# Three layers' normalisation and the outer products moved from ScalarE to GpSimd in a four-layer graph-attention stack

### What does this kernel compute?

```python
h = jnp.maximum(_layernorm(x), 0.0)      # at the head of every layer
# layers 0 and 3: additive attention
e = (Wh @ a1)[:, :, None] + (Wh @ a2)[:, None, :]     # Wh: h through W
alpha = softmax(where(adj > 0, leaky_relu(e, 0.2), -1e9))
x = x + alpha @ Wh                                    # layer 0: elu(alpha @ Wh)
# layer 1: 8 heads, q, k, v of h
w = softmax(where(adj == 0, -inf, q @ k.T / sqrt(32)))
x = x + concat(w @ v) @ Wo.T + bo
# layer 2: one edge score for each of four edge types
e_c = leaky_relu((h * a_c) @ h.T, 0.2)
x = x + softmax(where(adj == c + 1, e_c, -9e15)) @ h
```

### What does the change do?

For layers 0, 1 and 3 the normalised rows are written by GpSimd as an affine step (factor times input plus offset), without the rectifier; the rectifier is applied by ScalarE as it copies the turned rows to `hT`. Layer 2 keeps its rectified rows on ScalarE. The first outer product of layers 0 and 3 is written by GpSimd and no longer by ScalarE. All orders are laid out anew: among others the turning and gathering of layer 2 goes over into the next pass, the first scores of layer 1 move from stage 0 to stage 1, ScalarE's list begins at another point of the loop, and `load_adj` moves to the stage of `load_x`. The lists of TensorE, VectorE and ScalarE are cut here to a few lines each.

```diff
 PE_ORDER = [
...
-    (1, "edge_rest"), (1, "edge_turn", 2), (1, "edge_turn", 0), (1, "edge_turn", 3), (1, "edge_turn", 1), (0, "v", 0),
-    (1, "edge_gather", 1), (1, "edge_gather", 3), (1, "edge_gather", 0), (1, "edge_gather", 2), (0, "scores", 0, 1, 0),
-    (0, "qk", 2), (0, "scores", 0, 3, 0), (0, "v", 1), (0, "probs_turn", 0, 1, 0), (0, "scores", 0, 2, 0),
-    (0, "scores", 0, 0, 0), (1, "turn", 3, 1), (1, "turn", 3, 0),
+    (2, "edge_turn", 2), (2, "edge_turn", 1), (2, "edge_turn", 0), (2, "edge_turn", 3), (1, "qk", 3),
+    (2, "edge_gather", 3), (1, "scores", 0, 1, 1), (1, "scores", 0, 1, 0), (1, "scores", 0, 0, 0), (2, "edge_gather", 2),
...
+    (0, "gather", 0, 2), (0, "gather", 0, 3), (0, "gather", 0, 1), (1, "census"), (1, "turn", 2, 1), (1, "turn", 2, 0),
+    (0, "gather", 0, 0), (1, "edge", 3), (1, "edge", 2), (1, "edge", 1), (1, "edge", 0), (0, "turn", 1, 0),
+    (0, "turn", 1, 1), (1, "edge_rest"), (0, "qk", 1), (0, "qk", 0), (0, "qk", 2), (0, "v", 0), (0, "v", 1),
 ]
...
 ACT_ORDER = [
-    (1, "hi", 1), (2, "edge_exp", 2), (2, "edge_exp", 0), (2, "edge_exp", 3), (2, "edge_exp", 1), (1, "hi", 0),
...
+    (2, "elu_parts", 0), (2, "turn_copy", 1, 0), (2, "turn_copy", 1, 1), (3, "edge_rest"), (2, "hi", 1), (2, "hi", 0),
+    (3, "edge_exp", 1), (3, "edge_exp", 2), (3, "edge_exp", 3), (3, "edge_exp", 0), (3, "edge_copy_odd", 1), (2, "hi", 2),
...
+    (1, "elu_parts", 2), (1, "elu_parts", 3), (2, "relu", 2), (1, "elu_parts", 1), (2, "turn_copy", 2, 1),
+    (2, "turn_copy", 2, 0), (2, "edge_scale"),
 ]
...
 POOL_ORDER = [
-    (4, "rstd", 2), (3, "rstd", 1), (3, "add_bias"), (2, "rstd", 0), (2, "convert"), (4, "rstd", 3), (3, "edge_clear"),
+    (2, "rstd", 0), (2, "affine", 0), (3, "add_bias"), (4, "rstd", 3), (4, "affine", 3), (2, "convert"),
+    (4, "outer", 3, 0), (4, "outer", 3, 2), (4, "outer", 3, 1), (4, "outer", 3, 3), (2, "outer", 0, 3),
+    (2, "outer", 0, 2), (3, "edge_clear"), (2, "outer", 0, 0), (2, "outer", 0, 1), (3, "rstd", 2), (2, "rstd", 1),
+    (2, "affine", 1),
 ]
 
 SP_ORDER = [
-    (1, "load_x"), (2, "part", 0), (2, "stack", 0), (0, "load_adj"), (4, "store"), (2, "part", 1), (2, "stack", 1),
+    (1, "load_adj"), (4, "store"), (1, "load_x"), (2, "part", 0), (2, "stack", 0), (2, "part", 1), (2, "stack", 1),
 ]
...
+                    if name == "affine":
+
+                        l, = args
+                        i, x = half_of(l), layer_input(l)
+                        moved = turned[l + 1].count(pool, graph - 1) if l == 0 else None
+                        ready = rstd_ready[l].count(pool, graph)
+                        pool.wait_ge(consts_chain, 2)
+                        pool.wait_ge(rstd_ready[l].sem, ready)
+                        if l == 0 and (not isinstance(graph, int) or graph > 0):
+                            pool.wait_ge(turned[1].sem, moved)
+                        for t in range(NT):
+                            last = nc.gpsimd.tensor_scalar(hs[i][:, t], x[:, t], rstd[:, l, t:t + 1], norm_bias[:, l, t:t + 1],
+                                                           ALU.mult, ALU.add)
+                        last.then_inc(normalized[l].sem, 1)
+                    if name == "outer":
+                        l, j = args
+                        i = half_of(l)
+                        read = gathered[l].count(pool, graph - 1)
+                        ready = exps_ready[l].count(pool, graph)
+                        pool.wait_ge(consts_chain, 2)
+                        pool.wait_ge(exps_ready[l].sem, ready)
+                        if outer_ready[l].first(("outer", l, j)) and (not isinstance(graph, int) or graph > 0):
+                            pool.wait_ge(gathered[l].sem, read)
+                        nc.gpsimd.tensor_scalar(gat_pT[i][:, j], z_lo[i][:, :], bcol[:, i, j:j + 1], None,
+                                                ALU.mult).then_inc(outer_ready[l].sem, 1)
                     if name == "convert":
                         masks_ready.wait(pool, graph - 1)
                         adjc_copied.wait(pool, graph - 1)
@@ -665,7 +691,7 @@
                                                 adj_in[:, :, :].rearrange("p t n -> p (t n)"),
                                                 5.0, -1.0, ALU.min, ALU.max).then_inc(converted.sem, 1)
                     if name == "add_bias":
-                        relu_done[1].wait(pool, graph)
+                        normalized[1].wait(pool, graph)
                         nc.gpsimd.tensor_tensor(xs[0][:, :, :], xs[0][:, :, :],
                                                 bo_bc[:, :].unsqueeze(1).to_broadcast([P, NT, D]),
                                                 ALU.add).then_inc(bias_added.sem, 1)
@@ -694,13 +720,12 @@
                     if name == "relu":
                         l, = args
                         i, x = half_of(l), layer_input(l)
-                        if l in (0, 2):
-                            turned[l + 1].wait(act, graph - 1)
+                        turned[3].wait(act, graph - 1)
                         rstd_ready[l].wait(act, graph)
                         for t in range(NT):
                             last = nc.scalar.activation(hs[i][:, t], x[:, t], ACT.Relu, bias=norm_bias[:, l, t:t + 1],
                                                         scale=rstd[:, l, t:t + 1])
-                        last.then_inc(relu_done[l].sem, 1)
+                        last.then_inc(normalized[l].sem, 1)
                     if name == "turn_copy":
                         l, k = args
                         if l == 0:
@@ -709,7 +734,8 @@
                         if l == 2:
                             projected[3].wait(act, graph - 1)
                         turned[l].wait(act, graph, ("turn", l, k))
-                        nc.scalar.copy(hT[half_of(l)][:, k], banks[bank_of["turn", l, k]][:, :]).then_inc(turn_copied[l].sem, 1)
+                        nc.scalar.activation(hT[half_of(l)][:, k], banks[bank_of["turn", l, k]][:, :],
+                                             ACT.Copy if l == 2 else ACT.Relu).then_inc(turn_copied[l].sem, 1)
                     if name == "copy_features":
                         l, t = args
                         if features_copied[l].first(("copy_features", l, t)):
@@ -735,14 +761,6 @@
                         nc.scalar.activation(z_hi[i][:, :], z_hi[i][:, :], ACT.Exp, scale=SLOPE - 1.0)
                         nc.scalar.activation(z_lo[i][:, :], z_lo[i][:, :], ACT.Exp,
                                              scale=1.0 - SLOPE).then_inc(exps_ready[l].sem, 1)
-                    if name == "outer":
-                        l, j = args
-                        i = half_of(l)
-                        if outer_ready[l].first(("outer", l, j)):
-                            gathered[l].wait(act, graph - 1)
-                            exps_ready[l].wait(act, graph)
-                        nc.scalar.activation(gat_pT[i][:, j], z_lo[i][:, :], ACT.Copy,
-                                             scale=bcol[:, i, j:j + 1]).then_inc(outer_ready[l].sem, 1)
                     if name == "elu_parts":
                         t, = args
                         elu_scale_ready.wait(act, graph, ("elu_scale", t))
@@ -1142,7 +1160,7 @@
                         l, k = args
                         i = half_of(l)
                         if turned[l].first(step):
-                            relu_done[l].wait(pe, graph)
+                            normalized[l].wait(pe, graph)
                         turn(now, step, lambda q: hs[i][:, q, k * P:(k + 1) * P]).then_inc(turned[l].sem, 1)
                     if name == "project":
                         l, t = args
```

More of the change, by code:

```diff
@@ L38 @@
 PE_ORDER = [
[L39 to L58, removed]
@@ L59 @@
-    (0, "adjacency", 1), (1, "output", 0), (1, "output", 1), (0, "gather", 0, 2), (0, "gather", 0, 0),
-    (0, "gather", 0, 3), (1, "turn", 2, 1), (1, "turn", 2, 0), (0, "gather", 0, 1), (1, "edge", 2), (1, "edge", 3),
-    (1, "edge", 0), (1, "edge", 1), (0, "turn", 1, 0), (0, "turn", 1, 1), (0, "qk", 1), (0, "qk", 0), (0, "qk", 3),
-    (1, "edge_rest"), (1, "edge_turn", 2), (1, "edge_turn", 0), (1, "edge_turn", 3), (1, "edge_turn", 1), (0, "v", 0),
-    (1, "edge_gather", 1), (1, "edge_gather", 3), (1, "edge_gather", 0), (1, "edge_gather", 2), (0, "scores", 0, 1, 0),
@@ L64 @@
-    (0, "qk", 2), (0, "scores", 0, 3, 0), (0, "v", 1), (0, "probs_turn", 0, 1, 0), (0, "scores", 0, 2, 0),
-    (0, "scores", 0, 0, 0), (1, "turn", 3, 1), (1, "turn", 3, 0),
+    (2, "edge_turn", 2), (2, "edge_turn", 1), (2, "edge_turn", 0), (2, "edge_turn", 3), (1, "qk", 3),
+    (2, "edge_gather", 3), (1, "scores", 0, 1, 1), (1, "scores", 0, 1, 0), (1, "scores", 0, 0, 0), (2, "edge_gather", 2),
+    (1, "scores", 0, 2, 0), (1, "scores", 0, 3, 0), (1, "scores", 0, 0, 1), (2, "edge_gather", 0), (2, "edge_gather", 1),
@@ new lines @@
```

(94 more changed lines are left out.)

3 lines of the change are left out of this document (2 added, 1 removed).

### What did one profiled run look like?

One profiled execution on the slowest core, in us unless ns is written; L12 is line 12 of the kernel. 1 busy time (PEld: TensorE's weight loads), 2 busy tenths in 40 slices (PEclk: granted clock), 3 DMA queues, 4 the chain that ended last, 5 costly groups with the idle time before them and its releaser, 6 DMA issues. The chain is left out here.

```text
span 3184.5 us, 66580 instructions
## 1 busy us (share of the span) xinstructions
PE 2932.5 (92%) x22132; PEld 2170.2 (68%) x22132; DVE 2417.0 (76%) x6298; ACT 2360.5 (74%) x5314; POOL 349.1 (11%) x364
## 2 busy tenths in 40 slices
...
GB/s 70 47 54 61 61 43 26 53 59 59 59 48 17 53 59 59 59 51 15 52 59 59 59 49 23 47 58 59 59 59 16 50 53 59 59 59 22 24 47 7
DMA packets 145092, 154.26 MB, mean 48 GB/s; under 512 B 11648, under 2 KB 128640, under 8 KB 145024
## 3 DMA queue, kind: packets, MB, share of 16 engines
...
## 5 line engine op out<-in xcount | busy, mean ns | idle before, releaser
L965 DVE CUSTOM_DVE_ANT_0 row_scores<-bank,mask 128x512 f32<-128x512 f32 x1024 | 691.3, 689 | 270.5 <-issue 190.6
L762 ACT ACTIVATE row_scores<-row_scores,rowmin 128x512 f32<-128x512 f32 x1024 | 741.0, 729 | 3.3 <-DVE rowmin L965 3.1
L1116 PE MATMUL bank<-ident,row_scores 128*128 128x128 f32 x4096 | 596.6, 278 | 29.5 <-ACT attend_probs L771 11.9
L1116 PEld LDWEIGHTS bank<-ident,row_scores 128*128 128x128 f32 x4096 | 465.0, 141 | 153.6 <-issue 66.8
L771 ACT COPY attend_probs<-bank 128x512 f32<-128x512 f32 x768 | 440.6, 590 | 67.5 <-PE bank L1116 59.0
L655 POOL TENSOR_TENSOR rstd<-veps,minus_half 128x4 f32<-128x4 f32 x128 | 129.9, 1015 | 2716.9 <-DVE veps L876 2716.9
L1122 PE MATMUL bank<-ks,qs 96*128 96x512 f16 x1024 | 357.9, 384 | 28.6 <-DVE rowmin L965 14.0
L701 ACT ACTIVATE hs<-xs,norm_bias,rstd 128x256 f32<-128x256 f32 x384 | 198.7, 588 | 163.0 <-POOL norm_bias L658 162.8
L1218 PE MATMUL bank<-attend_probs,values 128*32 128x128 f32 x8192 | 278.3, 277 | 0.2 <-ACT attend_probs L771 0.2
L1122 PE MATMUL bank<-w_scored,hT 128*128 128x258 f32 x1024 | 271.1, 388 | 2.6 <-ACT hT L712 2.5
L1122 PE MATMUL bank<-wh,back_probs 128*128 128x257 f32 x1024 | 245.0, 382 | 9.7 <-DVE back_probs L908 9.7
...
## 6 DMA issues: line engine op xcount, KB each, us to landing
...
```

The lines of the kernel that those rows point to most:

```text
L762: nc.scalar.activation(row_scores[:, slot], row_scores[:, slot], ACT.Exp, scale=-1.0, bias=rowmin[:, gr, n:n + 1], accum_out=row_den[:, gr ...
L965: nc.vector.tensor_tensor_reduce(out=row_scores[:, slot_of(gr, hh, t)], in0=banks[bank_of["scores", gr, hh, t]][:, :], in1=mask[0][:, t], ...
L1116: last = nc.tensor.transpose(bank[:, t * P:(t + 1) * P], src(t), ident[:, :])
```

### How long did it take before?

| | |
|---|---|
| time, median of 3 | 3180.77 us (3177.84 to 3182.71) |
| profiled execution: its own time, span | 3186.38 us, 3184.5 us |
| TensorE (PE) busy | 2932.5 us, 92% |
| VectorE (DVE) busy | 2417.0 us, 76% |
| ScalarE (ACT) busy | 2360.5 us, 74% |
| GpSimd (POOL) busy | 349.1 us, 11% |
| mean granted TensorE clock | 0.986 |

### What did the forecast say?

TensorE was taken as the bound, busy 2087 of 2200 us in the steady stretch. A third of 27 graphs' idle time (about 133 us), 44 us, was to come off the kernel before, giving 3137 us, range 3070 to 3200.

### Did it help?

Slower: a run takes 0.64% more time than it did.

The changed kernel takes 3201.62 us (median of 4 runs, 3200.73 to 3202.97) against 3181.74 us (4 runs) for the kernel before: a ratio of 1.0064 with a 95% interval of 1.0046 to 1.0081. It is slower by about 20 us, where 44 us of gain were forecast.

The account below looks back on a forecast made before the run.

Parts of the forecast that it names:

- 44 us of gain: Across 27 graphs, a third of TensorE's idle time (about 133 us) was expected back: 44 us.
- it has room: GpSimd, busy 10.9 us of a 96.3 us graph, was said to have room for 7 to 17 us more.
- 0.93 to 2.3 ns an element: GpSimd's estimated rate for the moved work, by its conversion and addition rows: 7 to 17 us a graph.
- The adverse case: Late GpSimd outer products hold VectorE's queue, delaying row minima; TensorE loses 2 us more a graph: 3245 us; slower 0.26.
- the third of the idle time: TensorE's idle time in 27 graphs, about 133 us: a third, 44 us, returns through ScalarE's shorter queue and redone order.
- the 382 us of the sum: Work taken from ScalarE: normalisation 66.5 + 132.5 us and twice the 91.5 us outer-product row, 12 us a graph.
- fill and drain would stay: Fill and drain of the kernel, as chains of latency, were expected to stay unchanged.
- the unchanged work of TensorE: The change was said to leave TensorE's work alone and shorten only what TensorE waits for.
- layer 2's normalisation would keep the wait for normalised rows: Layer 2 keeps its ScalarE step, so TensorE's longest wait, 39.2 us or 1.45 us a graph, partly stays.

### Why was the prediction wrong?

**The main cause.** The changed kernel is slower because GpSimd's outer products hold VectorE up, and TensorE waits for the row minima that VectorE makes behind them, 1.40 + 0.28 us in a pass. With the products back on ScalarE and all else as changed, the kernel took 3181.5 us, level with the 3182.0 us before. With the products left on GpSimd but VectorE no longer waiting (a faster form of the instruction, 0.69 us at the median instead of 1.56, and GpSimd's 1.8 us clearing of the edge tile moved to an idle time) it took 3141.2 us: 60 us less than the changed kernel and 41 less than before. Either of those two edits alone gave 3193.8 and 3200.1 us: with the products faster, the clearing fell beside a copy of VectorE and held that up instead.

**The step that failed: "it has room".** The prediction priced the moved work at 0.93 to 2.3 ns an element, 7 to 17 us a graph, found room for it on GpSimd, and set nothing against the gain of 44 us. GpSimd has room (19 us more a graph, 30% busy), but that was not the question: VectorE's queue stood before its products. The price was off in one part. The affine step lay inside the bounds (2.16 ns), the outer product outside them (3.06 ns, 1.57 us against ScalarE's 0.72); two instructions of another shape and form did not bound a third. Yet the price alone was not it: at 0.69 us (1.35 ns an element), inside the bounds, the kernel was still 12 us slower than before, until the clearing was moved too.

**What was left out: that GpSimd slows VectorE.** Beside an outer product, layer 3's weighing step took 1.17 us instead of 0.74 (mean over all 958 ns against 747), and the 0.43 us copy of the denominators took up to 2.4 us beside GpSimd in the run with the faster product alone. The row minima, which read one operand from PSUM, stayed at 0.68 us. The Trainium skill ("SBUF — State Buffer", section "Who interferes with whom") says that a VectorE instruction with two SBUF inputs contends with a GpSimd instruction that reads SBUF, that copies in a two-port mode contend as well, and that one with a single SBUF input outside those modes does not. These traces agree on which instructions suffer; that the copy ran in such a mode no run shows. Not all of this slowing cost time: in the kernel of 3141.2 us the weighing steps still take 956 ns in the mean, and TensorE's wait behind them is gone. What cost time was the waiting for late products added to it, and, once that was gone, the slowed copy.

**The adverse case had the right mechanism and the wrong size.** It said that the outer products would come late, VectorE's queue would stand before its weighing step, the row minima would be late and TensorE would lose 2 us more a graph, 3245 us in all. The trace shows that chain: 0.90 and 0.37 us of VectorE's waiting, 0.43 us of slowing twice, and 1.40 + 0.28 us of TensorE's wait for row minima in a pass. What it left out is that the new orders take other waits away, the old ones for row minima at other places (31.2 us from 300 to 2900 us) and those for ScalarE's copies and exponentials (10.4 and 7.3 us), so that a graph grew by 0.32 us (95.34 to 95.66), not by 2. Slower was given a chance of 0.26.

**That ScalarE's shorter queue would give TensorE time back was not borne out.** No row stood behind the third of the idle time that was to come back. Under the old orders, moving the normalisation of three layers off ScalarE took 187 us of its work away and cost 23 us (3205.4 us); 15 of them went when GpSimd's conversion was put ahead of the affine step again (3190.1 us). There was no net gain in either. With both parts moved under the old orders it was 3217.7 us. ScalarE's relief was also smaller than the 382 us of the sum, 307 us: the instructions of a row overlap with others at their ends, so that rows add up to more than the engine's busy time (before, 2762 against 2360.5 us). Whether the gain of 41 us of the kernel with both edits needs the new orders, and how much of it they would bring with all work left on ScalarE, was not tried.

**That fill and drain would stay was wrong by a few us.** The first gather of layer 0 waits 10.9 us for its weights in place of 6.5, the last of layer 3 12.7 in place of 9.7. With the products back on ScalarE these waits were 6.5 and 9.6 us: four products one after another, each 0.85 us longer than on ScalarE, had nothing to hide them.

**Right** were the unchanged work of TensorE (2932.5 and 2935.4 us) and that layer 2's normalisation would keep the wait for normalised rows (39.2 us before, 33.6 after, with 9.3 more for GpSimd's rows). That the kernel with both edits, at 3141.2 us, lies close to the forecast of 3137 us is luck as far as these runs show: it needed two edits that the forecast did not have, and a shorter ScalarE queue was never seen to bring a gain.
